# Graph attention with residual and layer norm: nine masks of a chunk move from TensorE to GpSimd, and the first graph's prologue is laid out anew

## The chip, the cores and the metric

One core of one Trainium2 chip runs the kernel. The metric is the device time of one execution in microseconds. The kernel before takes 1255.73 us, the median of three runs.

## The reference

Eight graphs of 1500 nodes with 64 features are each put through graph attention with four heads of size 16. The adjacency `adj` is 0 or 1 and about 0.5% dense, and it masks the softmax. Afterwards the bias, a relu, the residual `x` and a layer norm are applied.

```
feats   = einsum('bnf,hfo->bhno', h, kernel)
f_self  = einsum('bnf,hfd->hbnd', h, attention_kernel)
f_other = einsum('bnf,hfd->hbdn', h, attention_kernel_2)
scores  = einsum('hbnd,hbdm->hbnm', f_self, f_other)
masked  = a * scores;  masked = where(masked >= 0, masked, 0.2 * masked) / 4
masked  = masked + where(a == 0, -1e9, 0)
attn    = softmax(masked, axis=-1) * where(a == 0, 0, 1)
out     = relu(einsum('bhnm,bhmo->bhno', attn, feats) + bias)
y       = layernorm(x + out)
```

## The kernel before

**Tiling.** A graph has 1500 nodes, in 12 tiles of 128. A chunk is four tiles of rows n (512, and 476 in the third chunk of a graph), so there are three chunks for each graph and 24 in all. A chunk is worked through in 24 steps `u`: each step is one tile of columns m (12 of them) with two of the four heads. Chunks are numbered k, graphs g, and the place of a chunk in its graph is c = 0, 1, 2.

**A step.** TensorE computes the transposed scores of two heads into one of two halves of the PSUM tensor `scores`. For each head it writes first the mask, as a product of `mask_t` with the identity `eye_b` (L752), and then adds the product of `k_stack` and `q_stack` (L754). ScalarE applies the leaky relu (Prelu, L495) from `scores` into `exps`, a ring of eight steps in SBUF. After every second step it takes the exponential of the pair of steps before (L474, `exp_pair`). So the two steps of a pair are followed by two more Prelus before their exponential. TensorE multiplies `exps` with `values` three pairs later into `attended` (L722, `attend`). Step g of the scores waits for the Prelu of step g - 2. The attend of a pair waits for its exponential.

**Beside it, for the next chunk.** The softmax needs the largest score of every row ahead of the chunk. TensorE computes the raw scores of chunk k + 1 a second time, 16 times (four tiles, four heads), 1024 columns into two banks of `turn` ("wide") and 476 into the third ("narrow") (L697). VectorE takes the masked maximum of each (L537 wide, L546 narrow). The next wide product waits until VectorE has read the last one, and so does the next narrow one. These uses are spread over 36 slots of a chunk, three for each pair of steps; the table `uses` sets the order on TensorE and VectorE. Each `x_t`, `q_k`, `values` or `finish` use keeps three slots (`HOLD`) free of maxima. In chunk c = 0 the factors of the next graph are made (`q_k`, two uses, L657), in c = 1 its values (L665), in c = 2 the transposed x of the graph after it (`x_t`, L649). The maxima give a shift for each row, which GpSimd splits into three bf16 parts (`make_shift`, L377 to L390), TensorE turns (L686, slot 28), VectorE copies (L564) and a DMA writes into `q_stack` (L252). The scores of chunk k + 1 wait for this DMA.

**The stacks.** The factors are split into three bf16 parts `part1`, `part2`, `part3`. Twelve DMAs for each head, 48 for a graph, copy rows of them into `q_stack` and `k_stack` (`load_stacks`, L226 and L228). SyncE's queue issues them during chunk c = 1. For the first graph, SyncE and ScalarE share them.

**GpSimd.** It makes the bf16 masks of chunk k + 2 from the adjacency (`make_mask`, L352, at steps 1, 3, 7 and 9), splits the factors (L365, L367, at step 22), adds the residual (L396 to L404, step 13), makes the shift (step 17) and the norm (L409 to L416, step 23). `add_mask` exists in the code, but `POOL_STEPS` is empty. SyncE turns the masks into `mask_t` with four transposing DMAs for each chunk (L246).

**The prologue.** All weights must land before anything starts. The first graph's x, factors and values go through `turn` one after the other. VectorE first clears `mask` and `values` and copies `own_head` into both halves of `k_stack` (L517). Then the stacks are loaded, and 16 early maxima of 1500 columns (L697 and L524) alternate between `turn` and `scores`, in the order of heads. The four tiles of a head stand together. After the last one come the shift and its DMA, and then the first scores.

## Time and profile before

| | |
|---|---|
| median of three runs | 1255.73 us (1254.9 to 1258.28) |
| the profiled execution | 1256.75 us, span 1254.8 us |
| TensorE busy | 1138.2 us, 91% of the span |
| ScalarE busy | 1075.9 us, 86% |
| VectorE busy | 806.7 us, 64% |
| GpSimd busy | 353.9 us, 28% |
| first Prelu | at 72.29 us |

Busy matmul time is modelled and overlaps, so the chain of waits, which shows the time from one start to the next, tells more of TensorE than its share. ScalarE's instructions overlap too where they follow each other closely. The profiled execution took 1.0 us more than the median, and 1.95 us of it lie around the span.

### The profile page before, as it was taken

What the parts mean: (1) busy time and instruction counts of PE and PEld (TensorE: products, weight loads), DVE (VectorE), ACT (ScalarE), POOL (GpSimd) and SP (SyncE); (2) the same over time, 40 slices, a digit from 0 to 9 for tenths busy, and PEclk for the clock granted to TensorE, in tenths of its full rate; (3) what the DMA queues carried; (4) which work ended last, traced back from release to release, by engine and by line L of the source; (5) the groups of instructions that cost most, each with busy time, mean ns of one, the idle gap of its engine ahead of it and who ended that gap; (6) DMA issues with size and microseconds to landing.
All of it is one profiled execution on the core that took longest, in us unless ns stands there. A gap on an engine that the chain in (4) does not pass through costs nothing.

```text
span 1254.8 us, 17294 instructions
## 1 busy us (share of the span) xinstructions
PE 1138.2 (91%) x6178; PEld 400.1 (32%) x6256; DVE 806.7 (64%) x1883; ACT 1075.9 (86%) x907; POOL 353.9 (28%) x482
## 2 busy tenths in 40 slices
PE   2768999989999999989999899999999899999984
PEld 1122333323333233323333233333333233333321
DVE  6846766766866666857667668667668566777500
ACT  1047899999999899998999899998999989999995
POOL 3041331331322413324313413224133233131221
PEclk9999999999999999999999999999999999999997
DMA  5780654516806267324746168052664146333000
GB/s 146 202 241 18 123 134 124 155 25 130 232 21 165 43 143 199 66 106 89 172 124 156 25 130 234 18 165 54 170 160 94 65 94 175 116 61 56 7 13 4
DMA packets 216741, 139.83 MB, mean 111 GB/s; under 512 B 197360, under 2 KB 198512, under 8 KB 216656
## 3 DMA queue, kind: packets, MB, share of 16 engines
q1 hardware_dynamic: 214112, 137.44, 43.7%
q10 hardware_dynamic: 2544, 1.29, 0.5%
q8 instruction: 49, 0.80, 0.3%
q14 instruction: 36, 0.29, 0.1%
HBM read 78.28 MB, written 3.07 MB: 65 GB/s over the span
## 4 chain that ended last, share of the span: by engine, by line
PE 74%; DVE 15%; ACT 6%; issue 3%; POOL 1%; SPq 1%; DMA 0%; DVEq 0%; ACTq 0%; POOLq 0%
PE turn L697 20%; PE attended L722 17%; PE scores L754 17%; PE scores L752 15%; DVE masked_out L537 8%; ACT exps L495 3%; ACT exps L474 2%; DVE masked_out L524 2%; DVE rest L573 1%; DVE masked_out L546 1%; PE turn L657 1%; PE turn L691 1%; ACT part L460 1%; PE turn L665 1%; PE turn L686 1%
## 5 line engine op out<-in xcount | busy, mean ns | idle before, releaser
L495 ACT ACTIVATE exps<-scores 128x1024 f32<-128x1024 f32 (+3 forms) x576 | 567.8, 1009 | 142.7 <-PE scores L754 137.7
L537 DVE CUSTOM_DVE_ANT_0 masked_out<-turn,mask 128x1024 bf16<-128x1024 f32 (+1 forms) x368 | 449.8, 1222 | 238.6 <-PE turn L697 230.6
L474 ACT ACTIVATE exps<-exps 128x2048 f32<-128x2048 f32 (+3 forms) x288 | 539.8, 1875 | 0.0
L754 PE MATMUL scores<-q_stack,k_stack 108*128 108x512 bf16 (+3 forms) x1152 | 432.4, 375 | 9.4 <-DMA q_stack<-shift_rows 4.1
L752 PE MATMUL scores<-mask_t,eye_b 128*128 128x512 bf16 (+3 forms) x1074 | 403.6, 376 | 7.7 <-ACT exps L495 7.7
L697 PE MATMUL turn<-k_stack,q_stack 96*128 96x512 bf16 (+1 forms) x1128 | 361.5, 385 | 44.8 <-DVE halves L537 16.2
L722 PE MATMUL attended<-exps,values 128*32 128x512 f32 (+3 forms) x2304 | 303.6, 599 | 3.0 <-ACT exps L474 3.0
L546 DVE CUSTOM_DVE_ANT_0 masked_out<-turn,mask 128x476 bf16<-128x476 f32 (+1 forms) x368 | 238.8, 649 | 46.2 <-PE turn L697 43.2
L697 PEld LDWEIGHTS turn<-k_stack,q_stack 96*128 96x128 bf16 (+1 forms) x1128 | 97.2, 100 | 338.6 <-DVE halves L537 120.0
L752 PEld LDWEIGHTS scores<-mask_t,eye_b 128*128 128x128 bf16 (+1 forms) x1152 | 115.6, 100 | 186.5 <-ACT exps L495 42.2
L754 PEld LDWEIGHTS scores<-q_stack,k_stack 108*128 108x128 bf16 (+1 forms) x1152 | 115.6, 100 | 116.6 <-issue 0.8
L352 POOL TENSOR_SCALAR mask<-adj_in 128x1500 bf16<-128x1500 f32 x96 | 143.1, 1491 | 20.5 <-DMA adj_in<-in_adj_dram 12.1
L377 POOL TENSOR_SCALAR clipped<-top 128x16 f32<-128x16 f32 x24 | 4.8, 201 | 405.8 <-DVE top L557 364.8
L396 POOL TENSOR_TENSOR hidden<-hidden,bias_row 128x256 f32<-128x256 f32 x24 | 17.5, 730 | 317.2 <-DVE hidden L587 317.2
L722 PEld LDWEIGHTS attended<-exps,values 128*32 128x32 f32 (+1 forms) x2304 | 45.7, 108 | 115.7 <-issue 110.4
L416 POOL TENSOR_SCALAR normed<-hidden,moments,rstd 128x64 f32<-128x64 f32 x96 | 54.6, 584 | 2.7
L573 DVE TENSOR_TENSOR rest<-turn,part 128x384 f32<-128x384 f32 x32 | 16.3, 552 | 52.4 <-ACT part L460 52.4
L568 DVE COPY sums<-attended 128x512 f32<-128x512 f32 (+1 forms) x24 | 16.2, 676 | 47.3 <-PE attended L722 47.3
L409 POOL TENSOR_SCALAR var_eps<-moments 128x4 f32<-128x4 f32 x24 | 4.8, 201 | 118.1 <-DVE moments L600 118.1
L546 DVE DVE_READ_ACCUMULATOR2_ANT halves<- 128x1 f32 (+1 forms) x368 | 30.4, 83 | 0.0
L537 DVE DVE_READ_ACCUMULATOR2_ANT halves<- 128x1 f32 (+1 forms) x368 | 30.3, 82 | 0.0
L564 DVE CAST shift_rows<-turn 12x512 bf16<-12x512 f32 x24 | 16.7, 697 | 18.1 <-PE turn L686 18.0
(58 smaller groups left out, 370.5 us busy)
## 6 DMA issues: line engine op xcount, KB each, us to landing
adj_in<-in_adj_dram SPq DMA_DIRECT2D x88, 750.0 KB, 5.7
q_stack<-part SPq DMA_DIRECT2D x180, 46.9 KB, 2.3
k_stack<-part SPq DMA_DIRECT2D x180, 46.9 KB, 2.2
adj_in<-in_adj_dram SPq DMA_DIRECT2D x8, 468.8 KB
x_in<-in_x_dram SPq DMA_DIRECT2D x8, 352.0 KB
residual<-in_x_dram SPq DMA_DIRECT2D x16, 128.0 KB
out_dram<-normed SPq DMA_DIRECT2D x16, 128.0 KB
mask_t<-mask SPq DMA_TRANSPOSE x96, 4.2
```

The source lines that it names most:

```text
L352: gp.tensor_scalar(mask[0:rows, k % 2, t, 0:N], adj_in[0:rows, n % ADJS, :], -1.0, MASKED, ALU.add, ALU.mult).then_inc(mask_ready, 1)
L416: last = gp.tensor_scalar(normed[:, t, :], hidden[:, t, :], moments[:, t, 0:1], rstd[:, t:t + 1], ALU.subtract, ALU.mult)
L474: act.activation(both, both, ACT.Exp, scale=SCALE).then_inc(probs_ready, 1)
L495: act.activation(exps[m, g % EXPS, :, 0:width(k)], scores[m, g % 2, :, 0:width(k)], ACT.Prelu, alpha=SLOPE).then_inc(leaky_done, 1)
L524: ve.tensor_tensor_reduce(out=masked_out[:, e % 2, :], in0=three_of_scores if e % 2 == 1 else three_of_turn, in1=mask[:, 0, t, 0:N], scale ...
L537: ve.tensor_tensor_reduce(out=masked_out[n, 0, 0:2 * CHUNK], in0=wide[n, :, :].rearrange("n b m -> n (b m)"), in1=mask[n, k % 2, t, 0:2 * ...
L546: ve.tensor_tensor_reduce(out=masked_out[n, 1, 2 * CHUNK:N], in0=narrow[n, 0:N - 2 * CHUNK], in1=mask[n, k % 2, t, 2 * CHUNK:N], scale=1.0 ...
L573: last = ve.tensor_tensor(in_pairs(rest, a)[:, odd], pairs_in_turn[:, odd], in_pairs(part1, a)[:, odd], ALU.subtract)
L697: return pe.matmul(into[0:rows, 0:width(a)], q_stack[0:PARTS, par(k), h, n0:n0 + rows], k_stack[0:PARTS, par(k), h, m0:m0 + width(a)], sta ...
L722: last = pe.matmul(attended[32 * h:32 * h + 32, 0:width(k)], values[m, par(k), mt, h, :], exps[m, g % EXPS, h % 2, 0:width(k)], start=mt = ...
L752: pe.matmul(into, eye_b[0:rows, 0:rows], mask_t[0:rows, k % 2, mt, 0:n], start=True, stop=False, skip_group_check=True)
L754: last = pe.matmul(into, k_stack[:, p, h, m0:m0 + rows], q_stack[:, p, h, n0:n0 + n], start=u in POOL_STEPS, stop=True, skip_group_check=True)
```

## The change

- `POOL_STEPS` becomes (0, 2, 4, 6, 8, 12, 14, 20, 22). In these nine steps of each chunk TensorE leaves the two mask products out. GpSimd adds `mask_t` to `exps` in place after the Prelu (`add_mask`, a tensor_tensor of 128x1024), and the exponential of the pair waits for it. The transposes of a later mask wait for the last add that reads the buffer.
- `make_mask` moves to steps 1, 3, 5 and 7, and `split` to step 11. The `q_k` uses move from slots 15 and 24 to 3 and 13. The stacks of the next graph are loaded in chunk c = 0: two heads ahead of the shift's DMA, two behind it. The load of x moves to the end of the chunk's list.
- Prologue: each DMA group of weights has its own semaphore. The first x goes through `turn`, the first factors through `turn` and a half of `scores`, the first values through the other half. GpSimd clears `values` and copies the first `own_head`; VectorE copies the second one later. SyncE loads the q rows of every head and ScalarE the k rows, h by h.
- The early maxima take tiles 0 and 1 of all heads first, then tile 2, then tile 3. The second graph's x_t and factors (`spare_pieces`) are made in `attended` behind six of these maxima, so the first chunk has neither an `x_t` nor `q_k` uses. GpSimd makes the masks of the second chunk ahead of `make_shift(0)` and splits the second graph's factors behind it.

```diff
-    POOL_STEPS = ()
+    POOL_STEPS = (0, 2, 4, 6, 8, 12, 14, 20, 22)
...
-        X_T_AT, Q_K_AT, VALUES_AT, FINISH_AT, SHIFTS_AT, SUMS_AT = 15, (15, 24), 15, 10, 28, 8
+        X_T_AT, Q_K_AT, VALUES_AT, FINISH_AT, SHIFTS_AT, SUMS_AT = 15, (3, 13), 15, 10, 28, 8
...
-        early_tops = [t * HEADS + h for h in range(HEADS) for t in range(CT)]
+        early_tops = [t * HEADS + h for h in range(HEADS) for t in range(2)] + list(range(2 * HEADS, CT * HEADS))
+        spare_pieces = {7: ("x_t", 0), 8: ("x_t", 1), 10: ("q_k", (0, 0)), 11: ("q_k", (0, 1)), 12: ("q_k", (1, 0)),
+                        13: ("q_k", (1, 1))}
...
@@ SyncE, prologue
-            load_stacks(sp, 0, (0, 2))
-            for t in range(CT):
-                turn_mask(0, t)
+            sp.wait_ge(part1_ready, 2)
+            for h in range(HEADS):
+                if h >= 2:
+                    load_adj(0, h)
+                for n in range(6):
...
+                    load_q_rows(sp, 0, h, n)
             for t in range(CT):
+                sp.wait_ge(mask_ready, t + 1)
+                load_adj(1, t)
+            for t in range(CT):
+                turn_mask(0, t)
+            load_shifts(0)
@@ SyncE, chunks
-                stacks = c == 1 and g + 1 < GRAPHS
+                stacks = c == 0 and g + 1 < GRAPHS
...
                         sp.wait_ge(scores_full, STEPS * k)
+                        sp.wait_ge(mask_added, pool_adds(k - 1, STEPS))
...
                 load_residual(k)
+                if stacks:
+                    sp.wait_ge(part3_ready, g + 3)
+                    load_stacks(sp, g + 1, (0, 1))
                 if k + 1 < CHUNKS:
                     load_shifts(k + 1)
+                if stacks:
+                    load_stacks(sp, g + 1, (2, 3))
                 if k > 0:
                     store_chunk(k - 1)
@@ GpSimd
-            MASK_AT, RESIDUAL_AT, NORM_AT, SHIFT_AT, SPLIT_AT = (1, 3, 7, 9), 13, 23, 17, 22
+            MASK_AT, RESIDUAL_AT, NORM_AT, SHIFT_AT, SPLIT_AT = (1, 3, 5, 7), 13, 23, 17, 11
...
+            copy_own_head()
             gp.wait_ge(padded, 3)
-            for t in range(CT):
-                make_mask(0, t)
+            for k in range(2):
+                for t in range(CT):
+                    make_mask(k, t)
             make_shift(0)
-            for t in range(CT):
-                make_mask(1, t)
+            split(1)
@@ ScalarE, prologue
+            for n in range(6):
+                load_k_rows(act, 0, 0, n)
...
+            last.then_inc(first_values, 1)
+            for h in range(1, HEADS):
+                for n in range(6):
+                    load_k_rows(act, 0, h, n)
+            for kind, arg in spare_pieces.values():
+                act.wait_ge(spare_full, spare_no[kind, arg])
...
@@ VectorE, prologue
-            ve.memset(mask[:, :, :, :], 0.0).then_inc(padded, 1)
+            ve.memset(mask[:, :, :, N:PADDED], 0.0).then_inc(padded, 1)
-            ve.memset(values[:, :, :, :, :], 0.0).then_inc(consts_ve, 1)
-            for p in range(2):
-                ve.tensor_copy(k_stack[PARTS:ROWS, p], own_head[PARTS:ROWS, :].rearrange(
```

Two pieces of code take part in this without a change of their own. In `add_mask`, GpSimd waits for the Prelu of its step; in `exp_pair`, ScalarE waits for `mask_added` where a step of the pair is in `POOL_STEPS`. In the scores, `if u not in POOL_STEPS` guards the mask product.

GpSimd, second chunk, steps 0 to 13. Before:

```order
L352 TENSOR_SCALAR mask<-adj_in 128x1500 x4
L396 TENSOR_TENSOR hidden<-hidden,bias_row 128x256
L400 TENSOR_SCALAR hidden<-hidden 128x256
L404 TENSOR_TENSOR hidden<-hidden,residual 128x256
L377 TENSOR_SCALAR clipped<-top 128x16
```

And after, in the same steps:

```order
L410 TENSOR_TENSOR exps<-exps,mask_t 128x1024
L403 TENSOR_SCALAR mask<-adj_in 128x1500
L410 TENSOR_TENSOR exps<-exps,mask_t 128x1024
L403 TENSOR_SCALAR mask<-adj_in 128x1500
L410 TENSOR_TENSOR exps<-exps,mask_t 128x1024
L403 TENSOR_SCALAR mask<-adj_in 128x1500
L410 TENSOR_TENSOR exps<-exps,mask_t 128x1024
L403 TENSOR_SCALAR mask<-adj_in 128x1500
L410 TENSOR_TENSOR exps<-exps,mask_t 128x1024 x2
L452 TENSOR_TENSOR hidden<-hidden,bias_row 128x256
L456 TENSOR_SCALAR hidden<-hidden 128x256
```

The first has the four masks in one run; the second has an add ahead of each of them and two more behind.

TensorE, first chunk, from one attend to the next (seventh pair of steps). Before:

```order
L722 MATMUL attended<-exps,values 32x512 x4
L752 MATMUL scores<-mask_t,eye_b 128x512
L754 MATMUL scores<-q_stack,k_stack 128x512
L752 MATMUL scores<-mask_t,eye_b 128x512
L754 MATMUL scores<-q_stack,k_stack 128x512
L697 MATMUL turn<-k_stack,q_stack 128x512 x2
L697 MATMUL turn<-k_stack,q_stack 128x476
L752 MATMUL scores<-mask_t,eye_b 128x512
```

And after:

```order
L828 MATMUL attended<-exps,values 32x512 x4
L801 MATMUL turn<-k_stack,q_stack 128x512 x2
L801 MATMUL turn<-k_stack,q_stack 128x476
L903 MATMUL scores<-q_stack,k_stack 128x512 x2
L801 MATMUL turn<-k_stack,q_stack 128x512 x2
L901 MATMUL scores<-mask_t,eye_b 128x512
L903 MATMUL scores<-q_stack,k_stack 128x512
```

The even step has lost its two mask products; the odd one behind it still has them. The products for the maxima stand closer together, with less work between them.

SyncE, prologue. After the change its queue holds:

```order
L245 DMA q_stack<-part 16x1500 x12
L269 DMA adj_in<-in_adj_dram 128x1500
L245 DMA q_stack<-part 16x1500 x6
L269 DMA adj_in<-in_adj_dram 128x1500
L245 DMA q_stack<-part 16x1500 x6
L269 DMA adj_in<-in_adj_dram 128x1500 x4
L273 DMA_TRANSPOSE mask_t<-mask 128x12x128 x4
L279 DMA q_stack<-shift_rows 12x4x512
```

Two of the first chunk's four adjacency tiles now stand among the q rows, and the second chunk's adjacency stands ahead of the first turned masks.

## Rows read from the trace of the kernel before

**Rows 1.** The page, busy time of each engine with its share of the span.

```profile
PE 1138.2 (91%) x6178; PEld 400.1 (32%) x6256; DVE 806.7 (64%) x1883; ACT 1075.9 (86%) x907; POOL 353.9 (28%) x482
```

**Rows 2.** Busy time by stretch: chunk periods c = 0, 1, 2, 1, and the tail.

```profile
core 0: us, PE busy (x) PEld busy (x) DVE busy (x) ACT busy (x) POOL busy (x), PEclk, DMA share, GB/s
222.00:272.10 50.10, 46.56 (x250) 15.76 (x255) 32.35 (x79) 46.44 (x40) 16.14 (x21) 1.00 0.40 108
272.10:321.70 49.60, 47.94 (x271) 17.43 (x275) 34.05 (x83) 44.60 (x38) 14.77 (x20) 1.00 0.55 115
321.70:367.70 46.00, 44.68 (x254) 16.51 (x254) 32.36 (x78) 43.29 (x38) 13.15 (x19) 1.00 0.49 139
1141.80:1186.90 45.10, 44.01 (x243) 15.86 (x251) 29.37 (x72) 43.35 (x36) 7.39 (x15) 1.00 0.22 42
1200.00:1240.00 40.00, 31.36 (x194) 9.08 (x196) 2.53 (x12) 39.87 (x35) 6.04 (x9) 1.00 0.03 7
```

**Rows 3.** VectorE's timeline, the shift copies (start us, us, instruction) of chunks 0, 3, 21.

```profile
66.75 0.70 DVE L564 CAST shift_rows<-turn 12x512 bf16<-12x512 f32 x1 [2.60 <-PE turn L686]
...
222.01 0.70 DVE L564 CAST shift_rows<-turn 12x512 bf16<-12x512 f32 x1 [0.49 <-PE turn L686]
...
1096.23 0.70 DVE L564 CAST shift_rows<-turn 12x512 bf16<-12x512 f32 x1
```

**Rows 4.** The chain of waits, 272.1 to 418 us: shares, then pieces (start, us).

```profile
by line: PE turn L697 22.7%; PE scores L754 19.1%; PE attended L722 18.7%; PE scores L752 17.3%; DVE masked_out L537 8.9%; issue 2.5%; DVE masked_out L546 1.5%; DVE rest L573 1.4%; ACT exps L495 1.4%; PE turn L691 1.2%; PE turn L657 1.2%; P
...
272.59 0.99 PE attended L722 x8
...
273.89 0.22 PE scores L752
```

**Rows 5.** ScalarE's timeline, where it runs without waits.

```profile
82.69 1.92 ACT L474 ACTIVATE exps<-exps 128x2048 f32<-128x2048 f32 x1
84.50 1.94 ACT L495 ACTIVATE exps<-scores 128x1024 f32<-128x1024 f32 x2
86.31 1.93 ACT L474 ACTIVATE exps<-exps 128x2048 f32<-128x2048 f32 x1
```

**Rows 6.** Groups by form on GpSimd (busy us, mean ns, idle before).

```profile
L352 POOL TENSOR_SCALAR mask<-adj_in 128x1500 bf16<-128x1500 f32 x88 | 131.6, 1495 | 19.4 <-DMA adj_in<-in_adj_dram 11.6 <-issue 1.0
...
L367 POOL TENSOR_TENSOR part<-rest,part 128x1536 bf16<-128x1536 f32 x7 | 21.8, 3108 | 0.6
...
L396 POOL TENSOR_TENSOR hidden<-hidden,bias_row 128x256 f32<-128x256 f32 x24 | 17.5, 730 | 317.2 <-DVE hidden L587 317.2
```

**Rows 7.** GpSimd's timeline across a chunk's end, the norm and the masks.

```profile
275.64 0.20 POOL L409 TENSOR_SCALAR var_eps<-moments 128x4 f32<-128x4 f32 x1 [1.93 <-DVE moments L600]
...
279.43 6.01 POOL L352 TENSOR_SCALAR mask<-adj_in 128x1500 bf16<-128x1500 f32 x4
```

**Rows 8.** GpSimd's mask line (min/median/max ns), then VectorE's timeline.

```profile
L352 POOL TENSOR_SCALAR mask<-adj_in x96: 1439/1442/4354, 12.6 to 1109.5; 128x1500 bf16<-128x1500 f32 x88, 92x1500 bf16<-92x1500 f32 x8
...
11.19 7.72 DVE L517 COPY k_stack<-own_head 12x6000 bf16<-12x6000 bf16 x2
```

**Rows 9.** VectorE's timeline in the prologue: third parts, first and last early maximum.

```profile
23.49 2.01 DVE L608 TENSOR_TENSOR part<-rest,part 128x768 bf16<-128x768 f32 x2
...
36.80 1.72 DVE L524 CUSTOM_DVE_ANT_0 masked_out<-turn,mask 128x1500 bf16<-128x1500 f32 x1 [11.30 <-PE turn L697]
...
62.21 1.72 DVE L524 CUSTOM_DVE_ANT_0 masked_out<-scores,mask 128x1500 bf16<-128x1500 f32 x1
```

**Rows 10.** The chain of waits, 60 to 74 us: the first shift's DMA.

```profile
67.47 2.78 DMA q_stack<-shift_rows
```

**Rows 11.** SyncE's queue (start us, us of issue).

```profile
287.90 7.69 SPq L246 DMA_TRANSPOSE mask_t<-mask  x4
...
296.59 0.59 SPq L228 DMA_DIRECT2D k_stack<-part  x1
297.22 0.59 SPq L226 DMA_DIRECT2D q_stack<-part  x1
```

277 lines of the change are left out of this document (194 added, 83 removed).

## The prediction

> **What bounds the kernel now.** I read the busy shares first: TensorE 91%, ScalarE 86%, VectorE 64%, GpSimd 28% [rows 1]. Two engines are close together, so taking work from one can gain no more than the distance to the other. The table of stretches gives the period of each kind of chunk: 50.1 us with `q_k` (c = 0), 49.6 with `values` (c = 1), 46.0 for the narrow one (c = 2), and 45.1 for a full chunk without such extras [rows 2]. Six graphs between the shift copies at 222.01 and 1096.23 us take 874.2 us, 145.7 each. The first graph, from the copy at 66.75, takes 155.3 [rows 3]. The chain says who sets this. In a whole graph some 80% of it is TensorE, 9% is VectorE's wide maximum (the next wide product waits until it has been read), and ScalarE's Prelu has 1.4% [rows 4]. So TensorE is the bound, in step with VectorE here and there. In the last chunk, which has no maxima to make, ScalarE is busy 39.87 of 40 us and TensorE only 31.4 at full granted clock [rows 2]. That shows the second bound and that a less busy TensorE keeps its clock.
>
> **ScalarE's floor.** Without waits an exponential starts 1.81 us ahead of the next two Prelus, and these take 1.81 us more: 3.62 us for a pair [rows 5], 43.5 for 12 pairs. The narrow chunk has 952 columns for 1024, some 41. Copies between (0.7 us each for `q_k`, twice, and `x_t`, 0.9 for `values`, my estimate from 768 columns beside 1024) make 44.9, 44.4 and 41.7: **131 us for a graph**. The change takes nothing from this.
>
> **TensorE.** A step loses two mask products of 0.22 us from start to start [rows 4]. Nine steps of a chunk lose 18 of them: 3.9 us in a full chunk, 3.65 in the narrow one, 11.5 for a graph. With all its present waits TensorE would then need 134.2 us. The relief sits in even steps alone, so maxima come closer together there. VectorE is busy 32 to 34 us of a chunk [rows 2], which leaves it room on average. But where 32 products for maxima share 27 free slots (a chunk with two `q_k` uses and a `finish`) it has some 34 us to do in nine pairs, for which ScalarE needs 32.6: there the chunk goes by VectorE, 1.5 us above the floor.
>
> **GpSimd's adds.** No add of this size is in the trace. Its nearest rows are tensor_tensor: 1536 elements (one input f32, one bf16, as here) in 3.11 us and 256 in 0.73 [rows 6]. The line between them gives 2.16 us at 1024. From below, one-input masks of 1500 in 1.44 to 1.50 give 0.98 us; from above, the rate of the 256-element row gives 2.9. I take 2.16, the line through both two-input rows, and 2.25 with the gap to the next. Nine of them are 20 us of a chunk, beside 13 to 16 busy now [rows 2]: enough room in a chunk, but not in its first third. There an add (2.25) and a mask (1.5) stand in each of four pairs, 3.75 us against ScalarE's 3.62. Also the norm stands ahead: from 275.64 to the masks at 279.43 it takes 3.8 us [rows 7]. Count from the end of the Prelu of step 22: its add ends at 2.3, the norm at 6.1, the first add of the next chunk at 8.3. ScalarE wants that result after an exponential, two Prelus, another exponential, two more Prelus and the Prelu of step 23, at 8.15. So ScalarE waits about 0.2 us there, then 0.13 in each of four pairs, some 0.7 us in a full chunk, and 1.1 in a narrow one, where a pair is 3.4 us.
>
> In a chunk c = 0 the split (1.5 and 3.1 us) at step 11 follows the fifth add: it can start near 19.8 us into the chunk and end at 24.5. The next adds end at 26.8 and 31.7 (with the residual between) and are wanted near 28 and 32: covered, by tenths of a microsecond. Without that cover it would cost up to 4.6 us in six chunks.
>
> **SyncE's queue.** The stacks now come in c = 0, and the shift's DMA stands behind 24 of their 48. They go out every 0.63 us [rows 11]. From `part3` at 24.5 us into the chunk 24 of them last until 39.7. The shift's copy is ready near 35 to 36, and its DMA needs 2.8 us [rows 10], so it lands at 42.5. TensorE wants the next chunk's scores at 43 or a little later. I cost this at nothing, and name the work that hides it: the last four pairs. If part3 is 2 us late, each of seven graphs pays 1 to 2 us. The turned masks (7.7 us of issue [rows 11]) slip from some 6 to 13 us into the next chunk and have its remaining 30 us.
>
> **Sum for a graph.** c = 0: 44.9 + 0.7 + 1.5 for VectorE = 47.1. c = 1: 44.4 + 0.7 + 0.6 for small waits such as the full chunk without extras has (45.1 where the floor is 43.5 and TensorE's own work 44.0 [rows 2]) = 45.7. c = 2: 41.7 + 1.1 + 0.4 = 43.2. Together 136.0, a gain of 9.7, or 58 us in six graphs. The first graph no longer has `x_t` and two `q_k` uses in its first chunk, where they squeezed 32 products for maxima into 16 slots: I put it at 139 for 155.3, a gain of 16. The last graph has chunks of 45 us already and a tail that belongs to ScalarE: 2 us.
>
> **The prologue.** The first parts are ready at 25.5 us, the first maximum starts at 36.80 and the last, at 62.21, is the sixteenth at 1.7 us each [rows 9]. Ahead of them VectorE spends 7.72 us from 11.19 on copies of `own_head` [rows 8], with the rest of the factors behind it. That copy leaves the path, and so do the wait for the last weight and the one bank that both halves share. I put the third parts at 15 us (10 earlier). Then ScalarE's queue issues 24 rows at 0.64, with 0.9 for the values between: the last head's rows land near 33.5. In the new order six maxima fit ahead of it and ten remain, 17 us, to 51 instead of 63.9. What is behind them (the shift and its DMA) stays. The second chunk's masks now stand ahead of `make_shift(0)`, but their adjacency goes out near 30 and should be there by 46. The spare pieces need 0.9 us of TensorE beside maxima of 1.7 on VectorE. I take **13 us**; 8 if the adjacency is late, 15 at best.
>
> **The sum.** 58 + 16 + 2 + 13 = 89 us off the span of 1254.8 gives 1165.8, with 1.95 around it 1167.7. The profiled execution was 1.0 above the median: **1167 us**.
>
> **Rivals.**
> (a) *GpSimd becomes the bound, slower.* The place is the first third of each chunk, where it has no idle time from the norm to the fifth add. Each 0.1 us on an add costs ScalarE 0.6 us there (steps 22, 0, 2, 4, 6 and 8 in a row), 13 us in 22 chunks. All 89 us are gone when an add takes 2.9, the upper bound; at 3.1 the kernel takes 1280 to 1290. For it: one mask took 4354 ns where the median is 1442, in the prologue, while VectorE copied `own_head` in SBUF [rows 8]. Against it: the seven 1536-element rows agree at a mean of 3.11 with VectorE at its maxima beside them [rows 6], and those read PSUM. The Trainium skill (GPSIMD Engine Reference, Specifications) says that GpSimd shares its SBUF interfaces with VectorE and contends with instructions that run in a two-port mode or have two SBUF inputs. By that rule the prologue's stretched mask is explained and the maxima, with one input in PSUM, leave the adds alone. If it held for the maxima as well, this rival would come true. 7%.
> (b) *TensorE and VectorE in lockstep.* The freed time turns into waits for the last maximum to be read. For it: VectorE's maxima are 9% of the chain, 13 us of a graph [rows 4], and the two mask products stood between them. If half of the 11.5 us goes this way a graph takes 140: 34 us in six graphs, 12 in the first, 2 and 13, 1195. 14%.
> (c) *ScalarE's floor is reached.* If neither GpSimd nor VectorE holds it up: 131 for a graph, 88 us in six, 22 in the first, 2 and 15, so 1129. For it: the last chunk runs so. Between this and my forecast 12%.
> (d) *Late shifts or an expensive first third*, adds of 2.5 to 2.8 us or a shift that lands 2 us late: 1205 to 1245. 7%.
> (e) *The adds only replace what they took off*, within 0.3% (about 4 us, what a measurement of this kernel can tell from no change): 2%.
>
> **Chances.** My forecast, 1140 to 1190: 58%. The range 1135 to 1205 leaves out the floor's lower end, (a), (d) and (e). Faster by over 0.3%: 91%; within: 2%; slower: 7%.
>
> **What would show it.** ScalarE's busy share above 90% and its Prelu in the chain in place of TensorE's products; adds of 2.1 to 2.3 us; ScalarE's waits for GpSimd below 25 us in all, at the first pairs of chunks; periods of 47, 46 and 43 us; the first Prelu at 59 us; no wait for `shift_rows`' DMA at a chunk's start. Adds of 2.5 us or more, or a shift that lands after TensorE wants it, would make the prediction wrong.

## The result, and the profile after

| | before | after |
|---|---|---|
| median | 1255.78 us (1254.9 to 1258.28, four runs) | 1216.29 us (1215.1 to 1218.02, four runs) |
| ratio | | 0.9684, 95% interval 0.9664 to 0.9703 |
| the profiled execution | 1256.75 us, span 1254.8 us | 1215.1 us, span 1213.4 us |
| first Prelu | at 72.29 us | at 64.66 us |

The kernel became 3.2% faster, 39.5 us. The forecast was 1167 us, 89 us faster, and 1216 lies outside its range of 1135 to 1205. The direction was right. More than half of the gain did not come.

The page of the kernel after, first the shares and the clock, then four groups of instructions (busy us, mean ns of one, idle time before them and what ended it):

```profile
PE 1068.9 (88%) x5824; PEld 350.7 (29%) x5824; DVE 807.4 (67%) x1876; ACT 1065.0 (88%) x914; POOL 808.9 (67%) x702
...
PEclk9989999989999899999999999999999999999998
...
L410 POOL TENSOR_TENSOR exps<-exps,mask_t 128x1024 f32<-128x1024 f32 (+3 forms) x216 | 451.2, 2089 | 322.1 <-ACT exps L586 316.2
L586 ACT ACTIVATE exps<-scores 128x1024 f32<-128x1024 f32 (+3 forms) x576 | 560.8, 1024 | 87.7 <-PE scores L903 85.6
L622 DVE CUSTOM_DVE_ANT_0 masked_out<-turn,mask 128x1024 bf16<-128x1024 f32 (+1 forms) x368 | 449.6, 1222 | 166.0 <-PE turn L801 154.0
L534 ACT ACTIVATE exps<-exps 128x2048 f32<-128x2048 f32 (+3 forms) x288 | 546.1, 1897 | 3.7 <-POOL exps L410 1.0
```

TensorE is 69 us less busy than in [rows 1] and GpSimd 455 us more, of which 451.2 are the 216 adds. The last row clears GpSimd: in all 288 exponentials ScalarE waited 1.0 us for an add. The second row has the loss. ScalarE waited 85.6 us for scores (10.8 of them ahead of the first Prelu, 4.1 at the start of the second chunk), so the engine that is late is still TensorE.

VectorE's timeline has the shift copies of the same three chunks as [rows 3]:

```profile
59.99 0.70 DVE L649 CAST shift_rows<-turn 12x512 bf16<-12x512 f32 x1 [2.59 <-PE turn L790]
...
199.08 0.70 DVE L649 CAST shift_rows<-turn 12x512 bf16<-12x512 f32 x1 [0.49 <-PE turn L790]
...
1059.29 0.70 DVE L649 CAST shift_rows<-turn 12x512 bf16<-12x512 f32 x1
```

They cut the kernel into the four terms of the sum:

| stretch | before | forecast | after | miss |
|---|---|---|---|---|
| to the first copy | 66.75 | 53.8 | 59.99 | 6.2 |
| first graph | 155.3 | 139.3 | 139.1 | -0.2 |
| six graphs | 874.2 | 816.2 | 860.2 | 44.0 |
| from the last of the three copies to the end | 158.6 | 156.6 | 154.1 | -2.5 |

The misses add up to 47.5 us, which is the forecast span of 1165.8 against 1213.4. Nearly all of it lies in the six graphs. The table of stretches, cut at the shift copies of one of them, narrows it down (columns as in [rows 2]):

```profile
199.10:247.60 48.50, 44.32 (x239) 13.78 (x238) 34.53 (x83) 44.73 (x39) 36.51 (x30) 1.00 0.44 111
247.60:299.50 51.90, 46.78 (x255) 15.71 (x254) 33.23 (x79) 45.13 (x39) 32.26 (x28) 0.93 0.57 141
299.50:343.30 43.80, 41.77 (x237) 14.04 (x236) 33.09 (x78) 42.94 (x38) 31.30 (x28) 1.00 0.45 109
```

Forecast were 47.1, 45.7 and 43.2. The first period misses by 1.4 us, the third by 0.6 and the middle one by 6.2 (in the six graphs it is 50.4 to 52.3, 307.6 us in all). It is also the only one of the three with a granted clock below 1 (0.93), and the page's PEclk row has an 8 at two such places. In the six graphs the middle periods have 0.93 twice and 0.97 four times, all the first periods have 1.00. The chain of waits there (start, us, what) shows both at once:

```profile
256.17 3.46 issue
259.63 1.01 PE scores L903 x2
...
261.49 0.43 PE scores L901
261.92 0.43 PE scores L903
...
263.60 1.87 PE attended L828 x8
```

TensorE stands for 3.46 us ahead of the first scores of a chunk. Afterwards a product of 512 columns takes 0.43 us from start to start, where it takes 0.22 in [rows 4], and eight attends take 1.87 where they took 0.99. That is the low one of the clock's two levels, 1.2 and 2.4 GHz. It lasts until about 266.7 us, some 7 us. By the clock of their periods, the next graph has as much of it (0.93), and the other four have some 3 us each (0.97; my estimate).

What the scores wait for stands in SyncE's queue, here with GpSimd's timeline of the same stretch behind it:

```profile
241.28 0.38 SPq L288 DMA_DIRECT2D residual<-in_x_dram  x1
241.70 0.58 SPq L245 DMA_DIRECT2D q_stack<-part  x1
...
256.24 0.60 SPq L249 DMA_DIRECT2D k_stack<-part  x1
256.88 0.87 SPq L279 DMA_DIRECT2D q_stack<-shift_rows  x1
```

```profile
232.73 3.11 POOL L423 TENSOR_TENSOR part<-rest,part 128x1536 bf16<-128x1536 f32 x1
...
240.52 0.73 POOL L460 TENSOR_TENSOR hidden<-hidden,residual 128x256 f32<-128x256 f32 x1
```

Read it backwards. The shift's DMA goes out at 256.88, 8.6 us after its row was ready (the copy at 247.54 ends at 248.2). It stands behind 24 stacks, which take 15.2 us. Their `part3` was ready at 235.84, but they started at 241.70. Ahead of them stands `load_residual`, which waits until the last residual buffer has been read: by the GpSimd add that ends at 241.25. SyncE goes on at 241.28.

That the wait for the residual, and the slow clock behind it, took the gain is a theory so far. The rivals: the 6.2 us come from GpSimd's adds, from TensorE and VectorE in lockstep, or from the 48 stack DMAs that now lie in another chunk.

### The profile page after: what moved, and what is told of

Its sections match the earlier page's. It is cut to its first block, busy times and chain, and to the rows that moved or that the text cites. A ratio compares the mean times of both kernels' runs of the same rounds, so it can differ in the third digit from the quotient of the medians.

```text
span 1213.4 us, 17299 instructions
## 1 busy us (share of the span) xinstructions
PE 1068.9 (88%) x5824; PEld 350.7 (29%) x5824; DVE 807.4 (67%) x1876; ACT 1065.0 (88%) x914; POOL 808.9 (67%) x702
## 4 chain that ended last, share of the span: by engine, by line
PE 45%; DVE 18%; issue 15%; ACT 10%; POOL 10%; ACTq 2%; DMA 1%; DVEq 0%; POOLq 0%
PE turn L801 14%; PE attended L828 11%; DVE masked_out L622 11%; PE scores L903 10%; ACT exps L586 7%; PE scores L901 6%; POOL exps L410 5%; DVE masked_out L631 2%; ACT exps L534 2%; POOL mask L403 2%; POOL normed L472 1%; ACTq L249 1%; DVE masked_out L609 1%; PE turn L769 1%; PE turn L761 1%
## 5 line engine op out<-in xcount | busy, mean ns | idle before, releaser
L410 POOL TENSOR_TENSOR exps<-exps,mask_t 128x1024 f32<-128x1024 f32 (+3 forms) x216 | 451.2, 2089 | 322.1 <-ACT exps L586 316.2
L586 ACT ACTIVATE exps<-scores 128x1024 f32<-128x1024 f32 (+3 forms) x576 | 560.8, 1024 | 87.7 <-PE scores L903 85.6
L622 DVE CUSTOM_DVE_ANT_0 masked_out<-turn,mask 128x1024 bf16<-128x1024 f32 (+1 forms) x368 | 449.6, 1222 | 166.0 <-PE turn L801 154.0
L534 ACT ACTIVATE exps<-exps 128x2048 f32<-128x2048 f32 (+3 forms) x288 | 546.1, 1897 | 3.7 <-POOL exps L410 1.0
L903 PE MATMUL scores<-q_stack,k_stack 108*128 108x512 bf16 (+3 forms) x1152 | 402.3, 380 | 38.5 <-issue 23.8
L801 PE MATMUL turn<-k_stack,q_stack 96*128 96x512 bf16 (+1 forms) x1128 | 367.4, 387 | 55.4 <-DVE halves L622 29.3
L901 PE MATMUL scores<-mask_t,eye_b 128*128 128x512 bf16 (+1 forms) x720 | 274.1, 381 | 6.3 <-ACT exps L586 5.5
L903 PEld LDWEIGHTS scores<-q_stack,k_stack 108*128 108x128 bf16 (+1 forms) x1152 | 110.1, 101 | 182.3 <-issue 47.5
L901 PEld LDWEIGHTS scores<-mask_t,eye_b 128*128 128x128 bf16 x720 | 72.3, 100 | 117.8 <-ACT exps L586 47.2
L456 POOL TENSOR_SCALAR hidden<-hidden 128x256 f32<-128x256 f32 x24 | 25.8, 1075 | 2.1
L681 DVE BATCH_NORM_STATS2 stats<-hidden 128x6 f32<-128x64 f32 x96 | 14.4, 213 | 17.9 <-POOL hidden L460 17.9
```

The lines of the kernel that those rows point to most:

```text
L410: gp.tensor_tensor(exps[m, g % EXPS, :, 0:n], exps[m, g % EXPS, :, 0:n], mask_t[m, k % 2, mt, 0:n].rearrange("m (a n) -> m a n", a=1).to_b ...
L456: gp.tensor_scalar(hidden[:, :, :], hidden[:, :, :], 0.0, 1.0, ALU.max, ALU.mult).then_inc(hidden_step, 1)
L534: act.activation(both, both, ACT.Exp, scale=SCALE).then_inc(probs_ready, 1)
L586: act.activation(exps[m, g % EXPS, :, 0:width(k)], scores[m, g % 2, :, 0:width(k)], ACT.Prelu, alpha=SLOPE).then_inc(leaky_by_act, 1)
L622: ve.tensor_tensor_reduce(out=masked_out[n, 0, 0:2 * CHUNK], in0=wide[n, :, :].rearrange("n b m -> n (b m)"), in1=mask[n, k % 2, t, 0:2 * ...
L801: return pe.matmul(into[0:rows, 0:width(a)], q_stack[0:PARTS, par(k), h, n0:n0 + rows], k_stack[0:PARTS, par(k), h, m0:m0 + width(a)], sta ...
```

## The experiments

All times are medians of four runs, ratios against runs of the kernel before on the same chip. Where three periods of a graph are given, they are those of the second graph; the seventh is 1 to 3 us shorter, so they add up to a little more than the mean of the six.

### The shift's DMA freed from the queue

**e1_shift_first** is the kernel after with all stacks behind the shift's DMA:

```diff
-                if stacks:
-                    sp.wait_ge(part3_ready, g + 3)
-                    load_stacks(sp, g + 1, (0, 1))
                 if k + 1 < CHUNKS:
                     load_shifts(k + 1)
                 if stacks:
-                    load_stacks(sp, g + 1, (2, 3))
+                    sp.wait_ge(part3_ready, g + 3)
+                    load_stacks(sp, g + 1, (0, 1, 2, 3))
```

> The changed kernel with the shift's DMA ahead of all 48 stack DMAs of the next graph, nothing else. In the changed kernel this DMA is issued 8.6 us after its data are ready (248.2 to 256.9 us) at the end of each c = 0 chunk; TensorE then waits 3.46 us and works at 0.43 us a product instead of 0.22 for the next 7 us. Theory A (late shift with the slow clock behind it is what took the missing gain of each graph): graphs go from 143.4 to 137 to 138 us, 5 to 6 us in seven graphs, so 1176 to 1182 us in all, and the chunk behind the stacks takes 46 to 47 us instead of 52. Rival B (TensorE and VectorE in lockstep, the late shift fills slack that another wait would take): 1208 us or more. Rival C (GpSimd is late in the first third): no change, 1214 to 1218.

Measured: 1187.11 us (1184.59 to 1190.1), 0.9451 [0.9431, 0.9471], 29.2 us less than after. The six graphs take 138.1 us each, with periods of 48.5, 45.5 and 44.7. The total is 5 us above the range of theory A and 21 us below that of rival B. The graphs are close to where theory A put them (137 to 138), but in the profiled execution the first shift copy stands at 65.27 us instead of 59.99: TensorE's granted clock was 0.57 from 44 to 58 us, where the kernel after had 0.99. The edit touches nothing there. The part on the prologue comes back to it.

**e2_residual_behind** keeps the order of the stacks and moves the one queue item ahead of them:

```diff
-                load_residual(k)
                 if stacks:
                     sp.wait_ge(part3_ready, g + 3)
                     load_stacks(sp, g + 1, (0, 1))
+                load_residual(k)
                 if k + 1 < CHUNKS:
                     load_shifts(k + 1)
```

> The changed kernel with the load of the residual behind the first 24 stack DMAs instead of ahead of them. The prediction took the stacks to start when the split is done; they started only at 241.7 us, when GpSimd had added the residual at step 13, for which this load waits. Theory A: the stacks start some 3 to 6 us earlier, the shift's DMA goes out when or shortly after its data are ready, and the result is within 3 us of the run with the shift ahead of all stacks. If the split, and not the residual, holds the stacks, they start at 240 or later and little changes (1210 to 1216).

Measured: 1180.83 us (1179.82 to 1186.3), 0.9409 [0.9387, 0.9431], **35.5 us less than after**. SyncE's queue, then the middle period in the table of stretches:

```profile
235.94 0.59 SPq L245 DMA_DIRECT2D q_stack<-part  x1
...
251.89 0.58 SPq L288 DMA_DIRECT2D residual<-in_x_dram  x1
252.53 0.87 SPq L279 DMA_DIRECT2D q_stack<-shift_rows  x1
```

```profile
247.60:293.10 45.50, 43.69 (x251) 15.04 (x256) 33.16 (x78) 44.93 (x39) 32.24 (x28) 1.00 0.62 156
```

The stacks start 0.1 us behind `part3`, the shift's DMA goes out 4.35 us earlier, and the middle period falls from 51.9 to 45.5 us (forecast 45.7) at full clock. The other two periods stay at 48.5 and 43.8, and the six graphs take 137.5 us each for 143.4. So the stacks are not the trouble in themselves: as many stand ahead of the shift as in the kernel after, and the DMA share of the chunk is higher (0.62 for 0.57). The place of the loss is settled: the six graphs are 35.3 us shorter by the traces, and the middle periods have all of it (the medians of the whole kernel differ by 35.5). The result is 6.3 us below e1_shift_first, where at most 3 were expected; by the traces 3.8 us of that lie in the six graphs, and the rest is the first copy, at 60.05 here.

**e3_pe_kept_busy** leaves the late DMA as it is and gives TensorE products to do while it waits, so that only the clock differs from the kernel after:

```diff
+                if c == 1 and k // CPG + 1 < GRAPHS:
+                    pe.wait_ge(*leaky_of(STEPS * k - 2))
+                    for _ in range(16):
+                        pe.matmul(scores[:, 0, 0, :], eye_b[:, :], mask_t[:, k % 2, 0, :], start=True, stop=True,
+                                  skip_group_check=True)
```

> The changed kernel; in the seven chunks behind stacks TensorE does 16 products of 512 columns more, into the half of scores that the next step overwrites, ahead of its wait for the shift's DMA. The wait itself stays. This separates the wait (3.46 us) from the slow clock behind it. If the clock costs some 2 to 3 us a graph, the kernel takes 1195 to 1203 us and no products of 0.43 us stand behind the wait; if ScalarE catches the slow stretch up anyway, 1213 to 1219 us.

Measured: 1206.61 us (1205.47 to 1207.26), 0.9603 [0.9587, 0.9619], 9.7 us less than after. That is less than the 13 to 21 us of the theory and more than the 3 that its rival allowed. TensorE's timeline has the added products (L892) and the first scores behind them:

```profile
258.20 3.40 PE L892 MATMUL scores<-mask_t,eye_b 128*128 128x512 bf16 x15
261.55 0.61 PE L908 MATMUL scores<-q_stack,k_stack 108*128 108x512 bf16 x2
```

The scores follow at 0.22 us a product. The six middle periods become 48.9 to 50.2 us, 295.9 in all for 307.6 in the kernel after and 272.2 in e2. So of 35.4 us about 11.7 were the slow clock behind the wait, and 23.7 the wait itself. The total shows 2 us less of it, mostly since the added products also stand in the first graph, where the stacks hold no shift's DMA up, and its middle period went from 49.9 to 53.1.

### What the adds bring, and what the new order brings

**e5_shift_first_no_adds** is e1_shift_first with TensorE making all masks again:

```diff
-    POOL_STEPS = (0, 2, 4, 6, 8, 12, 14, 20, 22)
+    POOL_STEPS = ()
...
-                        sp.wait_ge(mask_added, pool_adds(k - 1, STEPS))
```

> The kernel with the shift's DMA ahead of all stacks and POOL_STEPS empty: all mask products are back on TensorE, and GpSimd adds none. Against the same kernel with the nine adds it measures what the adds bring when the late shift is gone. Theory A: 2.5 to 3 us a chunk, so this kernel takes 60 to 70 us more, 1238 to 1248 us. Rival B (lockstep with VectorE, the relief turns into waits): less than 30 us more.

Measured: 1226.94 us (1225.52 to 1231.47), 0.9773 [0.9754, 0.9793]. The nine adds are worth the 39.8 us to e1_shift_first, and the new layout without them the other 29.4 us to the kernel before. The periods are 50.0, 48.2 and 46.0: one of the six graphs takes 143.9 us without the adds and 138.1 with them. The adds bring less than theory A had (60 to 70 us) and more than rival B allowed (30), so neither of the two holds alone.

TensorE gives up 11.5 us of a graph and the graph gains 5.8, half of it. The late shift took nearly all of that again: a graph of the kernel after takes 143.4 us, 0.5 less than one without adds and without the late shift.

**e12_adds_alone** is the reverse: the kernel before, with the adds and nothing else.

```diff
-    POOL_STEPS = ()
+    POOL_STEPS = (0, 2, 4, 6, 8, 12, 14, 20, 22)
...
+                        sp.wait_ge(mask_added, pool_adds(k - 1, STEPS))
```

> The kernel before with the nine adds a chunk and the wait of the transposes for them, nothing else: slots, stacks and prologue stay. With the shift's DMA ahead of the stacks, the adds were worth 39.8 us (1226.9 to 1187.1). If they bring the same here, 1212 to 1220 us; if the old places of the split (step 22, ahead of the next chunk's first add), of the q_k uses and of the masks spoil them, 1225 us or more.

Measured: 1290.88 us (1285.68 to 1291.69), 1.0261 [1.0235, 1.0287]: **slower by 34.4 us**. Its copies at 229.92, 277.33, 327.96 and 381.13 give periods of 47.4, 50.6 and 53.2. The chain of waits, 270 to 335 us, goes through GpSimd and then through SyncE's queue:

```profile
284.72 2.14 POOL exps L360
...
288.38 3.12 POOL part L368
...
295.27 2.09 POOL exps L360
...
308.47 0.63 SPq L246
...
311.00 0.92 SPq L226
...
328.90 0.59 SPq L228
```

The split stands at step 22, with the norm behind it and then the next chunk's adds and masks. GpSimd is in the chain from 284.72 to 308.47 with hardly a gap. The masks that SyncE has to turn (L246) are late, and the stacks behind them are still being issued at 328.9, after the shift copy of 327.96. In the kernel before, the last of them went out at 319.5. TensorE waits 57.5 us for `k_stack` in all, where it waited 8.8 us in the kernel before, and ScalarE waits 28.0 us for adds. This is rival (a)'s place, a full GpSimd around a chunk's end, and it came with adds of 2.1 us, not of 3.1. The moved split, `q_k` uses and stacks are therefore part of what makes the adds pay. Which of the three moves decides was not tried.

### VectorE's instructions with two SBUF inputs beside GpSimd

The rest of the loop's miss is 1.4 us in c = 0 and 0.6 in c = 2. One line of VectorE is new in size. The group of `top`, the maximum of two 16-element halves for each row, ahead of the shift (min/median/max ns), in the kernel before (L557) and after (L642), and with it one case on each engine's timeline:

```profile
L557 DVE TENSOR_TENSOR top<-halves x23: 174/176/177, 121.0 to 1182.8; 128x16 f32<-128x16 f32 x23
...
L642 DVE TENSOR_TENSOR top<-halves x23: 176/1185/1259, 102.8 to 1141.0; 128x16 f32<-128x16 f32 x23
```

```profile
294.08 1.26 DVE L642 TENSOR_TENSOR top<-halves 128x16 f32<-128x16 f32 x1
...
293.17 2.13 POOL L410 TENSOR_TENSOR exps<-exps,mask_t 128x1024 f32<-128x1024 f32 x1
```

Before, each took 176 ns. After, the shortest one does, and the median is 1185. The one at 294.08 ends at 295.34, and GpSimd's add ends at 295.30. Of the 23, 22 end like this, within 0.05 us of the end of a GpSimd instruction that was running (an add, or the residual's), and the one that met none took 176 ns: the instruction waits for the end of the one that runs. It stands ahead of further maxima on VectorE, for which TensorE waits.

**e8_top_by_reduce** (base: e2_residual_behind) computes the same from one operand:

```diff
-                ve.tensor_tensor(top[:, k % 2], halves[:, k % 2, 0], halves[:, k % 2, 1], ALU.max).then_inc(top_ready, 1)
+                ve.tensor_reduce(top[:, k % 2], halves[:, k % 2].rearrange("n s t h -> n t h s"),
+                                 mybir.AxisListType.X, ALU.max).then_inc(top_ready, 1)
```

> The kernel with the residual behind the first stacks (1180.8 us), with the maximum of the two halves taken by a tensor_reduce with one SBUF input instead of a tensor_tensor with two. That instruction of 16 elements took 0.18 us before the change and 1.19 us (median) after it. If two SBUF inputs make VectorE wait for an add of GpSimd, this one takes 0.2 to 0.3 us again; the kernel gains up to 1 us in 23 chunks, where VectorE sets the pace: 1160 to 1175 us, or within 3 us of 1181 if that wait is covered.

Measured: 1174.33 us (1173.34 to 1176.12), 0.9348 [0.9329, 0.9366], 6.5 us less than e2_residual_behind. A graph takes 136.7 us (48.5, 45.0 and 43.4). The same group:

```profile
L642 DVE TENSOR_REDUCE top<-halves x23: 185/188/189, 101.5 to 1099.0; 128x16 f32<-128x32 f32 x23
```

The spread is gone, from 23 instructions. c = 0 did not gain from it. Not all of the 6.5 us is this wait. By the traces the six graphs are 5.0 us shorter, the first one 0.3 and what follows the last copy 0.5; another 1.5 us lie ahead of the first copy, where this edit changes nothing and the third parts happened to take 3.06 us instead of 4.28.

**e7_masks_behind_parts** (same base) takes the other meeting of this kind away. In the prologue of the kernel after, VectorE's two third parts (two SBUF inputs) took 4.28 us where [rows 9] had 2.01, while GpSimd made its first masks. The edit lets GpSimd start on them only behind these parts:

```diff
             gp.wait_ge(padded, 3)
+            gp.wait_ge(part3_ready, 2)
```

> The kernel with the residual behind the first stacks (1180.8 us), with one wait more: GpSimd starts its first masks only when VectorE has made the third parts of the first factors. In the trace of the changed kernel these two VectorE instructions, with both inputs in SBUF, take 4.28 us together beside GpSimd's mask products, where the kernel before had 2.01. If GpSimd's masks stretch them, they take 2.0 us here, the k rows start some 2 us earlier and the kernel takes 1178 to 1180 us. If they are stretched by something else, no change.

Measured: 1177.97 us (1177.2 to 1178.18), 0.9374 [0.9354, 0.9394], 2.9 us less than its base. The first copy stands at 57.72 us for 60.05. VectorE's timeline of the kernel after, and then of this one:

```profile
12.58 4.28 DVE L707 TENSOR_TENSOR part<-rest,part 128x768 bf16<-128x768 f32 x2
```

```profile
12.57 2.01 DVE L708 TENSOR_TENSOR part<-rest,part 128x768 bf16<-128x768 f32 x2
```

### What holds the loop then

Two runs leave work out, to see which engine still holds a graph at 137.5 us (e2_residual_behind).

**e9_wide_maximum_halved** (base: e2_residual_behind) makes VectorE's wide maximum half as long. It leaves half of the columns out, so the output is wrong, and every maximum starts from 1000 so that all stays finite:

```diff
-                    out=masked_out[n, 0, 0:2 * CHUNK], in0=wide[n, :, :].rearrange("n b m -> n (b m)"),
-                    in1=mask[n, k % 2, t, 0:2 * CHUNK], scale=1.0, scalar=LOWEST,
+                    out=masked_out[n, 0, 0:CHUNK], in0=wide[n, 0, :],
+                    in1=mask[n, k % 2, t, 0:CHUNK], scale=1.0, scalar=1000.0,
```

> The kernel with the residual behind the first stacks (1180.8 us, 137.8 us a graph), with the wide maximum taken over 512 of its 1024 columns, so VectorE has some 0.5 us less for each of 368 wide maxima. This part of the computation is left out; the maxima start from 1000, so that all stays finite. Lockstep of TensorE and VectorE: if it holds what stands above ScalarE's floor of 131 us, graphs fall to 131 to 134 us and the kernel takes 1130 to 1155 us. If ScalarE's floor or GpSimd holds it, 1172 us or more.

Measured: 1154.53 us (1153.14 to 1155.02), 0.9187 [0.917, 0.9204], 26.3 us less than its base. A graph takes 134.0 us (46.2, 44.7 and 43.3).

```profile
PE 1047.7 (91%) x5755; PEld 351.6 (30%) x5824; DVE 630.0 (55%) x1876; ACT 1058.9 (92%) x914; POOL 808.5 (70%) x702
```

**e10_adds_halved** (same base) adds the mask for one of the two heads only, so that GpSimd's add takes 1136 ns in the mean. The other head's mask is left out and the output is wrong; the maxima start from 1000 here too:

```diff
-                gp.tensor_tensor(exps[m, g % EXPS, :, 0:n], exps[m, g % EXPS, :, 0:n],
-                                 mask_t[m, k % 2, mt, 0:n].rearrange("m (a n) -> m a n", a=1).to_broadcast(
-                                     [rows_of(mt), 2, n]), ALU.add).then_inc(mask_added, 1)
+                gp.tensor_tensor(exps[m, g % EXPS, 0, 0:n], exps[m, g % EXPS, 0, 0:n],
+                                 mask_t[m, k % 2, mt, 0:n], ALU.add).then_inc(mask_added, 1)
```

> The kernel with the residual behind the first stacks (1180.8 us), with each of GpSimd's adds on one of the two heads, 512 elements instead of 1024: the mask of the other head is left out in nine steps, and the maxima start from 1000, so that all stays finite. An add should take 1.1 to 1.2 us instead of 2.1. If GpSimd holds ScalarE up in the first third of a chunk (0.7 to 1.1 us a chunk by the prediction), the kernel takes 1160 to 1170 us; if not, within 4 us of 1181.

Measured: 1168.82 us (1168.31 to 1170.73), 0.9305 [0.9287, 0.9323], 12.0 us less. A graph takes 136.0 us (48.5, 44.8 and 42.9).

Halving VectorE's wide maxima brings 26.3 us and halving GpSimd's adds 12.0, of which up to 5.8 can be the wait of `top`, which a shorter add shortens too. So VectorE's maxima hold the loop more than GpSimd does. The gain in c = 0 (48.5 to 46.2) is the largest, and that is the chunk whose 32 products for maxima share 27 slots. Shorter adds leave this period at 48.5. But even then a graph stays at 134.0, above ScalarE's floor of 131.

### The prologue

**e11_three_together** is e2 with the edits of e7 and e8.

> Three edits of the changed kernel together: the residual's load behind the first stacks, the first masks behind the third parts, the maximum of the halves by tensor_reduce. They touch different places (the shift's way, the prologue, VectorE's wait for adds), so their gains should add: 1216.3 less 35.5, 2.9 and 6.5 is 1171.4 us, 1169 to 1174. If the second and third share a cause or one hides the other, 1174 to 1178.

Measured: 1173.07 us (1170.96 to 1173.33), 0.9332 [0.9319, 0.9346]. It is the fastest complete version: 43 us below the kernel after, 83 below before. Against e8 alone (1174.33, 0.9348) the intervals of the ratios overlap, so what e7 adds on top of e8 isn't resolved.

The chain of waits of the kernel after, 10 to 62 us, shows what else made the prologue 6.2 us longer than forecast:

```profile
14.67 2.20 DVE part L707
...
31.82 7.11 DMA k_stack<-part
38.98 1.45 PE turn L801 x3
40.56 1.16 DVE masked_out L609
```

The last k row is issued at 31.8 and lands 7.11 us later, where a row in the loop needs 2.1 by the page. The three products behind it take 1.45 us, and three from 44.00 us on take 0.83. By these durations TensorE is at its low level up to some 43 us, though the table below has 1.00 in its clock column for this stretch. The table of stretches has the 16 DMA engines full there, with the second chunk's adjacency in flight (share 1.05, 316 GB/s):

```profile
30.00:44.00 14.00, 9.85 (x28) 3.59 (x27) 10.18 (x13) 0.58 (x1) 6.57 (x5) 1.00 1.05 316
```

Two things were tried.

**e6_adj_behind_stacks** (base: e2_residual_behind) holds that adjacency back until the last head's stacks have landed:

```diff
+            sp.wait_ge(stacks_landed[3], 16 * 12)
```

> The kernel with the residual behind the first stacks (1180.8 us), with one wait more on SyncE in the prologue: the second chunk's adjacency is loaded only when the last head's stacks have landed. In the changed kernel the last k row is issued at 31.8 us and lands 7.1 us later, with the 16 DMA engines full. If those 3 MB hold it up, the last head's maxima start at 34 to 35 us instead of 39 and the first shift copy comes at 55 to 57 instead of 60, unless the later masks of the second chunk then hold the shift: 1176 to 1179 us, or about 1181 to 1184. If other traffic fills the engines, no change.

Measured: 1182.21 us (1178.78 to 1185.92), 0.9409 [0.9383, 0.9435]: no difference from its base that can be told. SyncE's queue shows when that landing came, since the held loads go out behind it:

```profile
36.14 2.02 SPq L269 DMA_DIRECT2D adj_in<-in_adj_dram  x4
```

ScalarE issued the last k row at 31.9 us, so it landed within 4.3 us instead of 7.1. That is the adjacency's price for this row, nearly 3 us. But the last head's maxima start at 39.50 us, only 1.1 us sooner than in the kernel after and not at the 34 to 35 that were expected. They no longer wait for a DMA; the maxima of the head before them do. Its last row, issued at 28.03 us, took 6.41 us, with the second chunk's adjacency still held back. Two tiles of the first chunk's adjacency stand among these rows, and whether they are the cause wasn't tried. Then the maxima follow each other up to 2.94 us apart instead of 1.65, and the first shift copy stands at 64.49. So this run says nothing on what the adjacency costs the kernel; something else had become late.

That is TensorE beside the spare pieces. **e13_prologue_busy** (base: e11) gives it eight products to do ahead of the wait for each of the heads 1 to 3, so that it would come to the spare pieces at high clock. They overwrite a bank that VectorE reads, so TensorE's wait for VectorE now stands ahead of them:

```diff
+                if e > 1:
+                    pe.wait_ge(early_read, e - 1)
+                if t == 0 and h >= 1:
+                    for _ in range(8):
+                        pe.matmul(scores[:, 0, 0, :] if e % 2 == 1 else turn[:, 0, :], eye_b[:, :],
+                                  mask[:, 0, 0, 0:CHUNK], start=True, stop=True, skip_group_check=True)
                 if t == 0:
                     pe.wait_ge(stacks_landed[h], 16 * 12)
-                if e > 1:
-                    pe.wait_ge(early_read, e - 1)
...
+            pe.wait_ge(consts_gp, 11)
+            pe.wait_ge(mask_ready, 1)
```

> The kernel with the three edits together (1173.1 us, its profile with the first shift copy at 57.7 us), with eight products of 512 columns on TensorE ahead of its wait for the stacks of heads 1, 2 and 3 in the prologue, into the bank that the next maximum overwrites. If the slow clock beside the spare pieces is what stretches the last maxima from 1.65 to 2.94 us each in some runs, they take 1.65 throughout here, the first shift copy comes at 55 to 57 us and the kernel takes 1168 to 1171 us, with little spread. If the last head's rows set the pace alone, 1172 to 1174.

Measured: 1176.75 us (1171.26 to 1179.77), 0.9368 [0.934, 0.9395]: no gain over e11, where 2 to 5 us were expected. The table of stretches of e11, and then of e13:

```profile
30.00:44.00 14.00, 9.63 (x27) 3.60 (x27) 11.36 (x15) 0.96 (x2) 7.20 (x5) 0.55 1.09 310
44.00:58.00 14.00, 8.17 (x28) 2.59 (x27) 11.37 (x16) 3.44 (x8) 2.42 (x7) 0.82 0.28 52
```

```profile
30.00:44.00 14.00, 10.09 (x44) 4.43 (x45) 11.80 (x15) 0.96 (x2) 6.83 (x5) 0.96 1.11 293
44.00:58.00 14.00, 12.64 (x23) 3.14 (x22) 9.40 (x13) 3.44 (x8) 0.00 (x0) 0.50 0.30 58
```

The products did raise the granted clock ahead of the spare pieces, from 0.55 to 0.96. Then it fell to 0.50, just in the stretch where the spare pieces and the maxima share TensorE, while in e11 it rose to 0.82. VectorE's timeline shows what that means, two maxima of e11 and two of e13:

```profile
46.52 1.71 DVE L610 CUSTOM_DVE_ANT_0 masked_out<-scores,mask 128x1500 bf16<-128x1500 f32 x1
48.16 1.72 DVE L610 CUSTOM_DVE_ANT_0 masked_out<-turn,mask 128x1500 bf16<-128x1500 f32 x1
```

```profile
49.66 1.72 DVE L610 CUSTOM_DVE_ANT_0 masked_out<-turn,mask 128x1500 bf16<-128x1500 f32 x1 [1.21 <-PE turn L803]
52.60 1.72 DVE L610 CUSTOM_DVE_ANT_0 masked_out<-scores,mask 128x1500 bf16<-128x1500 f32 x1 [1.21 <-PE scores L803]
```

1.64 us apart at high clock, 2.94 at low clock: each such maximum costs 1.3 us, and the first copy stands at 61.74 us for 57.66. **e14_prologue_busy_adj** (base: e13) adds e6's line.

> The kernel with the three edits and the products ahead of the stacks' waits, and the second chunk's adjacency loaded only when the last head's stacks have landed. If the late landing (6.4 to 7.1 us after issue) comes from those 3 MB, the last head's first maximum starts 1 to 3 us sooner than in the run without this wait and the kernel takes 1166 to 1169 us; if the two adjacency tiles among the q rows and the stacks themselves fill the engines, no change against it.

Measured: 1175.78 us (1175.3 to 1177.11), 0.9367 [0.9351, 0.9382]. That is no gain over e13, where 1166 to 1169 us were expected. The last head's maxima start at 37.51 us, for 37.47 in e13, and the first copy stands at 62.12. The chain of e13 shows why the adjacency could not matter to them:

```profile
34.78 1.90 PE turn L812 x8
```

In both runs it goes through the added products and the maxima before them, with no DMA behind 20.1 us, and in e14 the last stacks had landed by 33.49. So the added products had a cost of their own, and neither run prices the adjacency. What it costs the kernel after as a whole, and why the clock falls beside the spare pieces in one run and not in another, stays open. A difference of a few us between the medians of two runs with this prologue can come from this clock; the periods of the graphs do not show it.

## Why the prediction was wrong

**The failed step** is "SyncE's queue. [...] I cost this at nothing". It placed `part3` at 24.5 us into the chunk, the end of 24 stacks at 39.7 and TensorE's want at 43. In the kernel after, the chunk's first scores are these:

```profile
208.93 0.60 PE L903 MATMUL scores<-q_stack,k_stack 108*128 108x512 bf16 x2
```

Counted from there, `part3` came at 26.9, the shift's copy ended at 39.3, and TensorE wanted the next scores at 47.2. So the parts were 2.4 us late and the want was 4 us late, and the step would have held by a little: in e2 the shift's DMA goes out at 43.5 and needs 2.8, and nothing waits. What failed is the item that the step left out. `load_residual(k)` stands ahead of the stacks in the quoted diff and waits for GpSimd's residual add at step 13, which lies behind the split and one more mask add. So the stacks began 5.9 us after `part3`, not with it, and the shift landed at 50.7. The sentence "If part3 is 2 us late, each of seven graphs pays 1 to 2 us" had the right kind of loss at the wrong place: `part3` was 2.4 us late and in e2 that costs nothing. It also lacked its second half: after 3.5 us of waiting TensorE ran at its low clock for some 7 us (some 3 in four of the six graphs). e2 gives 35.5 us for both together, and e3 puts about 11.7 of them to the clock. Rival (d), late shifts, 1205 to 1245, is what happened; it had 7%.

**The other terms.**

- *First graph*: 139.3 forecast, 139.1 measured. The stacks do not hold a shift's DMA up here (it goes out at 106.06, right behind its copy at 105.34), and e2 left the graph alone. Without the adds it takes 143.2 (e5), so 12 of the 16 us are the new layout. The forecast had no working by chunk for this term, and the middle period is 49.9 us, 4.4 above that of the later graphs in e2, so that it came out within 0.2 us is in part luck.
- *c = 1*: 45.7 forecast; 45.5 in e2, where the shift is in time.
- *c = 0 and c = 2*: 47.1 and 43.2 forecast, 48.5 and 43.8 measured in the kernel after and in e2 alike. The 1.5 us "for VectorE" in c = 0 were a term of the right kind and too small: with wide maxima of half the length the period c = 0 is 46.2 (e9). The wait of `top` is 0.8 us of a graph, in c = 1 and c = 2 (e8). Part of rival (b), lockstep, is therefore in the result. A graph of e2 takes 137.5 us, 1.5 above my 136.0, where (b) had put 4.
- *The adds*: 2.16 us forecast, 2.134 measured at 128x1024. ScalarE's waits for them at the first pairs of chunks, 0.7 to 1.1 us a chunk, did not come (1.0 us in the whole kernel). Rival (a) did not come in the kernel after. e12 shows that it was near: with the split, the `q_k` uses and the stacks in their old places the adds cost 34 us.
- *The last graph*: 2 us forecast, 4.5 measured.
- *The prologue*: 13 us forecast, 6.8 measured. Three terms were too small. The third parts came at 16.9 us instead of 15, since GpSimd's masks stretched them (e7). The last row landed 7.1 us after its issue where my sum left some 2.2, in a stretch with full DMA engines: at 38.9 instead of 33.5. And from there to the first maximum of the last head (40.56) it took 1.6 us, where I had left 0.5. This maximum and nine more stand 1.66 apart, and the last one ended at 57.2 instead of 51: that is the 6.2 us. The sentence that the spare pieces need "0.9 us of TensorE beside maxima of 1.7" holds at high clock alone (1.64 us apart). At low clock it is 2.94.
- *What would show it*: ScalarE above 90% was asked for, 88% was found, and 90% in e2; "no wait for `shift_rows`' DMA at a chunk's start" was named as the sign, and it was the one that failed.

**The Trainium skill's rule** in rival (a) (GPSIMD Engine Reference, Specifications: contention with VectorE instructions in a two-port mode or with two SBUF inputs) was weighed for GpSimd's adds alone. The trace bears the exception for the maxima out: they have one input in PSUM and take 1222 ns in the mean at 128x1024, before and after, and no add took over 2150 ns. But the rule holds both ways, and VectorE's `top` with two SBUF inputs went from 176 ns to 1185. The Trainium skill (SBUF — State Buffer, Who interferes with whom) calls the shared ports an exclusive lock; the ends at 295.34 and 295.30 us agree with that. I had not asked which VectorE instructions would now meet a GpSimd that is twice as busy. That was some 5.8 us behind the first copy (e8) and 2.9 in and behind the prologue (e7).

## What to carry to other kernels

When a group of DMAs is moved in an in-order queue, write down every item ahead of it with the semaphore it waits for: one small load with a wait of its own made 24 others late, and swapping two lines brought 35.5 us, nearly as much as the 39.5 of the whole change. Work moved to an idle engine paid here only with a layout that leaves that engine free where the chain passes it (34 us slower without, 39.8 faster with), and then by half of what was taken off: VectorE, in step with TensorE, took part of the rest (e9). And a wait in front of TensorE should be priced with what follows it: here 3.5 us of standing brought some 7 us at half the clock.
